# Later places for two tiles' steps beside tile 0's expert blocks, in a four-stage sequence kernel

## The edit

`recur_at` and `emit_at` give, for tile 0's loop (t = 0), the step that stands at a place; for other tiles the place is the step's own number. Places of steps that are not named there hold nothing. So the int8 product (`recur` step 2) of tile 2 moves from place 2 to 5, dequantisation (3) to 6, its statistics (5) to 7, and steps from 7 on move by one. Of tile 1, the cell norm (`emit` step 0) moves from place 0 to 3, its turn (3) to 5, tanh (4) to 6, and steps from 7 on move by one (18.5 by a half). In the ramp `begin(2)` now stands ahead of `second(25)`, so that on GpSimd the `hid_lo` of block 1 comes before the cell norm of tile 1; and on TensorE the `down` product of block 0 stands ahead of the turn of the routing weights (`out(25)`) and no longer in tile 0's loop.

```diff
+        def recur_at(t, at):
+            if t:
+                return at
+            return {0: 0, 5: 2, 6: 3, 7: 5}.get(at) if at < 8 else at - 1
+
+        def emit_at(t, at):
+            if t:
+                return at
+            return {3: 0, 5: 3, 6: 4}.get(at) if at < 8 else 18.5 if at == 19 else at - 1
...
-        def ramp(recur, emit, begin, quantise=None, behind=lambda t, step: None, up_first=lambda: None):
+        def ramp(recur, emit, begin, quantise=None, behind=lambda t, step: None, up_first=lambda: None,
+                 first_down=lambda: None):
...
             begin(1)
-            second(24, 25)
+            second(24)
             begin(2)
+            second(25)
+            first_down()
             out(25, 26)
...
             def moe_tile(t, p, last=False):          # of TensorE; the same calls on the other engines
                 for j in range(NJ):
                     if t + 2 < NT:
-                        recur(t + 2, p, 2 * j)
+                        recur(t + 2, p, recur_at(t, 2 * j))
...
                     if not last:
-                        emit(t + 1, 1 - p, 2 * j)
+                        emit(t + 1, 1 - p, emit_at(t, 2 * j))
...
-                        emit(t + 1, 1 - p, 2 * j + 0.5)
-                    down(t, p, j)
+                        emit(t + 1, 1 - p, emit_at(t, 2 * j + 0.5))
+                    if t or j:
+                        down(t, p, j)
...
                     if t + 2 < NT:
-                        recur(t + 2, p, 2 * j + 1)
+                        recur(t + 2, p, recur_at(t, 2 * j + 1))
...
                     if not last:
-                        emit(t + 1, 1 - p, 2 * j + 1)
+                        emit(t + 1, 1 - p, emit_at(t, 2 * j + 1))
...
-                 begin, quantise, keep_busy, lambda: up(0, 0, 0))
+                 begin, quantise, keep_busy, lambda: up(0, 0, 0), lambda: down(0, 0, 0))
```

More of the change, by code:

```diff
@@ L1439, in moe_tile @@
                     if t + 2 < NT:
-                        recur(t + 2, p, k, 2 * j)
+                        recur(t + 2, p, k, recur_at(t, 2 * j))
                     if t + 3 < NT:
@@ L1452, in moe_tile @@
                     if t + 2 < NT:
-                        recur(t + 2, p, k, 2 * j + 1)
+                        recur(t + 2, p, k, recur_at(t, 2 * j + 1))
                     if t + 3 < NT:
```

## The program it belongs to

```python
x = _layernorm(x + linear_attention(x, Wq, Wk, Wv, Wo, bo))   # 16 heads of 8, causal, in chunks of 128
x_scale = max(abs(x).max() / 127, 1e-5)                       # over the whole tensor
x = _layernorm(x + int8_product(x, x_scale, weight_int8) * x_scale * weight_scale + bias)
# gated recurrence along the sequence
f, i, o, z = sigmoid, sigmoid, sigmoid, tanh of (x @ W.T + b)
c = f * c + i * z;  h = o * tanh(layer_norm(c) * ln_w + ln_b)
x = _layernorm(x + h)
# mixture of experts: 2 of 8 experts by softmax of the two largest logits, and a shared one
h = silu(x @ W1[e]) * (x @ W2[e]);  y = sum_e w[e] * (h @ W3[e])
x = _layernorm(x + y + (silu(x @ Ws1) * (x @ Ws2)) @ Ws3)
```

## The kernel as it stood

| | |
|---|---|
| time, median of 3 | 545.37 us (544.9 to 546.18) |
| the profiled execution's time | 545.77 us |
| its span | 544.0 us |
| TensorE busy in the span | 492.6 us (91%) |
| VectorE, ScalarE, GpSimd busy | 395.2, 325.0, 307.7 us |
| 226 to 240 us: TensorE busy, granted clock | 10.23 of 14 us, 0.88 |
| 240 to 272 us: TensorE busy, granted clock | 30.88 of 32 us, 1.00 |

### One profiled run, no edit

One profiled execution on the slowest core, in us unless ns is written; L12 is line 12 of the kernel. 1 busy time (PEld: TensorE's weight loads), 2 busy tenths in 40 slices (PEclk: granted clock), 3 DMA queues, 4 the chain that ended last, 5 costly groups with the idle time before them and its releaser, 6 DMA issues.

```text
span 544.0 us, 12688 instructions
## 1 busy us (share of the span) xinstructions
PE 492.6 (91%) x4293; PEld 395.6 (73%) x4293; DVE 395.2 (73%) x1100; ACT 325.0 (60%) x713; POOL 307.7 (57%) x416
## 2 busy tenths in 40 slices
PE   4899999999999697889999999999999999999993
PEld 3688888888887465667877677777677777777781
DVE  2276587686687776766887887887887887787673
ACT  3654765765762334357657657757757756756543
POOL 6744464364374113267576576676676667567562
PEclk9699999999999899989999999999999999999998
DMA  5610000000000000000000000000000000000001
GB/s 142 146 43 2 20 22 3 22 22 3 2 4 2 1 1 2 1 1 0 2 1 2 19 1 1 21 1 1 19 2 1 21 0 2 20 1 15 6 0 39
DMA packets 15061, 8.36 MB, mean 15 GB/s; under 512 B 1587, under 2 KB 14998, under 8 KB 14998
## 3 DMA queue, kind: packets, MB, share of 16 engines
q1 hardware_dynamic: 14998, 7.56, 5.2%
HBM read 5.46 MB, written 2.10 MB: 14 GB/s over the span
## 4 chain that ended last, share of the span: by engine, by line
PE 47%; DVE 17%; issue 13%; POOL 10%; ACT 9%; POOLq 1%; DVEq 0%; DMA 0%; SPq 0%; ACTq 0%
PE bank L1478 7%; PE bank0to L1553 5%; POOL hid_lo L970 5%; PE bank L1570 4%; PE bank L1595 4%; PE bank0to L1482 4%; PE bank0to L1486 4%; PE bank0to L1483 4%; PE bank L1482 3%; PE bank L1486 3%; PE bank L1483 3%; ACT x L581 3%; POOL rstd L929 3%; ACT hid_hi L693 2%; DVE cell L1279 2%
## 5 line engine op out<-in xcount | busy, mean ns | idle before, releaser
L970 POOL TENSOR_TENSOR hid_lo<-hid,hid_hi 128x512 fp32r<-128x512 f32 (+1 forms) x111 | 143.9, 1297 | 99.2 <-ACT hid_hi L693 95.4
L1401 DVE TENSOR_TENSOR gu<-bank0to,w_bc 128x512 f32<-128x512 f32 x88 | 60.7, 690 | 35.3 <-PE bank0to L1486 33.5
L1482 PE MATMUL bank0to<-x3T_hi,w_hi 128*128 128x512 f32 (+1 forms) x192 | 78.9, 411 | 0.0
L1486 PE MATMUL bank0to<-x3T_lo,w_hi 128*128 128x512 f32 (+1 forms) x192 | 76.4, 398 | 0.0
L1483 PE MATMUL bank0to<-x3T_hi,w_lo 128*128 128x512 f32 (+1 forms) x192 | 76.2, 397 | 0.0
L693 ACT ACTIVATE hid_hi<-hid 128x512 fp32r<-128x512 f32 (+1 forms) x112 | 70.0, 625 | 6.4 <-DVE hid L1409 6.0
L1068 DVE TENSOR_TENSOR scores<-bank0to,causal_half 128x768 f32<-128x768 f32 x32 | 30.6, 957 | 41.7 <-PE bank0to L1553 41.5
L1405 DVE TENSOR_TENSOR hid<-gu,bank0to 128x512 f32<-128x512 f32 x64 | 44.0, 688 | 21.4 <-ACT bank0to L682 19.8
L682 ACT ACTIVATE bank0to<-bank0to 128x512 f32<-128x512 f32 x64 | 37.6, 588 | 31.0 <-PE bank0to L1486 30.9
L1482 PE MATMUL bank<-hid_hi,w_hi 128*128 128x512 f32 (+1 forms) x112 | 45.1, 402 | 0.3 <-ACT hid_hi L693 0.3
L1486 PE MATMUL bank<-hid_lo,w_hi 128*128 128x512 f32 (+1 forms) x112 | 44.6, 398 | 0.7 <-POOL hid_lo L970 0.7
(11 more groups left out here) (230 smaller groups left out, 1183.6 us busy)
## 6 DMA issues: line engine op xcount, KB each, us to landing
x_cur<-in_L_attn_x_dram SPq DMA_DIRECT2D x8, 256.0 KB, 2.8
out_dram<-x SPq DMA_DIRECT2D x8, 256.0 KB, 2.3
w_ff<-in_L_ffn_W_dram SPq DMA_DIRECT2D x2, 704.0 KB, 6.0
w_ff<-in_L_ffn_W_dram SPq DMA_DIRECT2D x8, 88.0 KB, 4.9
w_ff<-in_L_ffn_Ws_dram SPq DMA_DIRECT2D x2, 176.0 KB, 6.6
w_nat<-in_L_attn_W_dram SPq DMA_DIRECT2D x1, 256.0 KB, 3.4
w_raw<-in_L_ffn_weight_int_dram SPq DMA_DIRECT2D x1, 128.0 KB, 4.4
w_ff<-in_L_ffn_Ws_dram SPq DMA_DIRECT2D x1, 128.0 KB, 4.9
```

The lines of the kernel that those rows point to most:

```text
L970: nc.gpsimd.tensor_tensor(hid_lo[b][0:m], hid[b][0:m], hid_hi[b][0:m].bitcast(F32), ALU.subtract)\
L1401: nc.vector.tensor_tensor(gu[j % 2][:], ps_u[j % 2][:], w_bc[p][:], ALU.mult)\
L1482: nc.tensor.matmul(o, w1, x_hi, start=first, stop=False)
L1486: return nc.tensor.matmul(o, w1, x_lo, start=False, stop=last)
```

## Expected

TensorE was taken to set the pace through tile 0's blocks, though often idle where the change acts. Terms of -3.6, +1.7, -0.9 and +0.3 us gave -2.5 us: 542.9 us expected, between 541.2 and 545.0.

## On the chip

Change in run time: +0.18%.

The changed kernel takes 546.58 us (545.72 to 547.1, 20 runs) against 545.8 us before (544.64 to 546.33, 20 runs): a ratio of 1.0018, 95% interval 1.0012 to 1.0025. It is slower by a little, and not faster by 0.5% as forecast.

What follows compares the result with a forecast made beforehand.

Steps and rivals of the forecast that it cites:

- wait for y_lstm: Tile 0, TensorE: VectorE's long run before y_lstm outlasts about 4.7 us of products, a new wait, +1.7 us.
- The gain up to block 6: Ramp and early tile 0: filled or shortened waits and a clock staying up, together -3.6 us when block 6 begins.
- The wait of 2.65 us for the cell norm: TensorE, early tile 0: replaced by a wait of about 1.5 us at block 2's down product, -1.1 us.
- the nine products at half speed: TensorE up to 237 us: 0.43 us per product against 0.23 later; less idle time keeps the clock up, -1.8 us.
- The cell norm of tile 2 at tile 1's start: It starts a place later and meets tile 1's start, +0.3 us.
- Two later waits for x mostly close, -0.9 us: TensorE, later in tile 0: two waits of 0.56 us for x mostly close, -0.9 us.
- TensorE had been busy for 30.88 of the 32 us from 240 us on: Stretch from 240 us on: TensorE this busy, so the -2.5 us should reach the end.
- The sum: Whole kernel: -3.6 us by block 6, then +1.7, -0.9 and +0.3 us, giving -2.5 us.
- The forecast for the other side, 546.5 us: Two new waits, 1.5 and 1.7 us, each drop the clock some 4 us; tile 1 late by 1.5 us; slower 0.08.

## Afterwards

### Why the prediction was wrong

The main cause: from the last norm of tile 1 and the first gate of tile 2 on, the shift by one place put steps of ScalarE and VectorE behind the block's own work in their lists, and the waits that this made on TensorE took back 3.83 us of a gain of 3.86 us: the stretch from the turn of tile 3's input to that tile's int8 product takes 36.45 us with the whole change and 32.62 us when only these steps are put ahead of the block's work again (31.72 us before the change). The other 0.90 us of the loss is the forecast wait for y_lstm and a longer one for a cell norm, less the waits for x that closed. With the whole change the kernel takes 546.58 us, 1.0018 times the time before (1.0012 to 1.0025). With nine places, seven on ScalarE and two on VectorE, executed ahead of the block's work, and TensorE's and GpSimd's lists left as the change has them, it takes 543.03 us, 0.9957 times the time before (0.9944 to 0.9971). With the late steps back at their old places on all engines it takes 542.06 us, 0.9938 times (0.9924 to 0.9951).

- **The gain up to block 6** was forecast as 3.6 us and measured as 3.86 us: the way from the write of the routing weights to the turn of tile 3's input fell from 14.46 to 10.60 us. The wait of 2.65 us for the cell norm became one of 0.96 us for GpSimd's `hid_lo` (forecast 1.5), and the nine products at half speed are gone: from 233.2 to 237.0 us the granted clock was 0.55 before and 1.00 after. That this gain would come was right, and so were its causes; the sizes partly made up for each other. The wait shrank by 1.69 us where 1.1 was forecast. For the slow products 1.8 us was forecast, nine times 0.20; the rows show 1.5 us, since the nine products up to the next turn took 3.72 us before (233.20 to 236.92 us) and nine such products took 2.20 us after (235.45 to 237.65 us); the last of the nine was no longer slow.
- **The wait for y_lstm** was forecast as 1.7 us and measured as 1.66 us. VectorE had the int8 stage, a block, statistics, the next tile's scaling and y_lstm in one run, as forecast.
- **The cell norm of tile 2 at tile 1's start** was forecast as 0.3 us more and measured as 0.34 us more (0.58 against 0.24).
- **"Two later waits for x mostly close, -0.9 us" failed.** One closed; the other grew from 0.56 to 1.14 us, so that 1.12 us became 1.14. For the one that grew, TensorE's turn went from place 15 to 16, with none of its blocks in between, so TensorE came no later to it; but ScalarE's second half of the norm went from 14 to 15. There it stands behind a silu and a `hid_hi`, and the norm, one piece before, was cut in two (248.80 and 250.54 us). The layer norm of tile 2 was cut likewise, without a wait; its turn went from 12 to 13, behind a block.
- **The step that failed most: nothing was put down for the gates and the routing.** The sum treats the late steps as if a move by one place left them as they stood to each other. But there are two places to a block, and an engine's own work on the block stands between the even and the odd one: a step that leaves an even place passes that work, and a step that leaves an odd place passes none. TensorE's products of the four gates (places 15 to 21) and its turn of the routing weights (25) left odd places and came no later among its blocks; ScalarE's tanh steps (16 to 22) and VectorE's input gate times z (20) and second routing part (22), for which TensorE waits at once or by way of VectorE's list, left even ones and came a block later. The tanh of a gate, which had come ahead of a block's silu and `hid_hi`, now came behind them, and the gate's bank was free only then: two waits of 0.47 us. On VectorE the input gate times z and the second routing part fell behind block products: 1.31 us for the routing weights; which of these two steps of VectorE counts for more, no run tells. These three waits, 2.25 us, were in no term. That TensorE had been busy for 30.88 of the 32 us from 240 us on was no ground for the gain to last: with the steps in their new order it was busy for 26.93.
- **The sum.** From the turn of tile 3's input to that tile's int8 product, 4.27 us more of waits (5.63 against 1.36) were measured where 1.1 us was forecast (1.7 - 0.9 + 0.3). The stretch grew by 4.73 us; the other 0.46 us fits what the list leaves out of each wait, about 0.17 us, with six waits in place of three.

That the chain could not be faster anyway was the strongest other explanation: TensorE being early, it would wait somewhere. It falls, since a change of ScalarE's list alone (544.29 us, 0.9977 times, 0.9969 to 0.9986) shortened this stretch from 36.45 to 34.35 us, and one of VectorE's list as well to 32.62 us. After both only 1.67 us for y_lstm, 0.57 us for the cell norm and a wait of 0.12 us for x are left there, against 5.63 us.

ScalarE kept to its list though a step's input was there: the last product of the forget gate started at 249.85 us and took 0.40 us, but its tanh began only at 253.79 us, right behind the `hid_hi` of 253.27 us. With the tanh ahead of this silu and `hid_hi` in the list, it began at 251.19 us. "The Trainium skill", page "PSUM — Partial Sum Buffer", section "Engine vs sequencer instructions", says that the queues of ScalarE, VectorE and GpSimd are strictly first in, first out. The trace agrees for ScalarE, by these times.

The forecast for the other side, 546.5 us, came close to the measured time but not for its reason: it had the clock fall again, and the granted clock stayed at 1.00 throughout tile 0.

The two parts of the change do not add up. The new places with the old ramp took 1.0030 times the time before (1.0019 to 1.0041), the new ramp with the old places 1.0015 times (1.0004 to 1.0026), both together 1.0018. By the traces, the ramp's new order delays the cell norm of tile 1: at the old places TensorE waits 4.14 us for it, and at the new ones it has blocks to do meanwhile. There the way to the turn of tile 3's input is 0.45 us shorter with the new ramp (10.60 against 11.05 us): three products of 0.23 us are done before, less a longer wait for `hid_lo` (0.96 us against 0.33).

### What to carry to other kernels

When steps of one pipeline are put at places between the blocks of another, look on every engine at what stands between two places, not only at the distance of producer and consumer: a shift by half a block turns "ahead of the block's own wait" into "behind it". A move by one place takes half of the steps past a block and leaves the other half where they were, so that producer and consumer come nearer to each other or drift apart. Here the early steps needed the shift and the late ones lost by it: with the late ones at their old places the kernel took 542.06 us. Moving them by whole blocks was not tried. A wait taken away in front of a stretch is worth only what the stretch behind it does not give back, so mark a point behind the stretch and compare there.

### What was not expected of the hardware

Before the change, TensorE's granted clock fell to 0.55 (233.2 to 237.0 us) behind idle times of 1.12 and 2.65 us with 2.8 us of work between them; with the ramp's part alone it fell to 0.60 (233.3 to 237.5 us) behind a single one of 4.14 us. Behind the waits of 0.96 and 1.66 us of the whole change, and behind one of 1.14 us with the new places and the old ramp, it stayed at 1.00. Whether the wait of 2.65 us would have been enough without the one before it, no run shows. In the slow stretch the products stand 0.43 us apart, at 1.2 GHz, and 0.23 us elsewhere, at 2.4 GHz. The Trainium skill, page "TensorE: Matmul & The Clock Gate", section "Wait — 56ns, not 53.3ns?", gives 426.7 and 215.7 ns for 512 columns back to back; the rows agree at the lower level and are some 0.015 us longer at the upper one. So the waits cost TensorE twice: 2.65 us of standing still in the longer one, and 1.5 us more for the slow products behind it.
